# Audio tower on one core: a written-out order of work, early chunks in other banks, and TensorE spreading the last chunk's weights

## The diff under test

The list of steps of every engine is written out for all 16 chunks (no loop), in another order. Chunks 1 and 2 do their convolution and their first layer norm in `HID[1]` and `HID[0]`, and their transposes of x no longer wait for the chunk before to be done with `HEAD`. In the last chunk the odd experts use the two banks of `RING[0]` for hidden values and `HEAD` for the output. The last chunk's gate weights don't go through memory: eight matmuls with a matrix of picks spread `cwT` into `RING[1]`, and VectorE copies them to `cwb`, two experts a copy. The calls of `keep_warm` differ: beside the first, which stays at 20, they come to 86 matmuls before chunk 3 is under way and 51 after chunk 13 in the kernel before, and to 30 and 21 in the changed one. The diff, cut to the new functions, to TensorE's list of the first steps, and to its list of the last chunk:

```diff
-        def lnbank(i):
-            return RING[i - 1][1] if i else HEAD
+        def head_bank(c):
+            return [HEAD, HID[1], HID[0]][c] if c < 3 else HEAD
+
+        def lnbank(i, c):
+            return RING[i - 1][1] if i else head_bank(c)
+
+        def hidden_banks(e, c):
+            return ring[0] if c == NCH - 1 and e % 2 else hid
+
+        def out_bank(e, c):
+            return HEAD if c == NCH - 1 and e % 2 else YB
 
         hin = [cf, h1, h2]
         hin_ready = [cf_ready, h1_ready, h2_ready]
...
-            def cw_in(q, c):
-                landed = held(16 * (c + 1))
-                if q == 0:
-                    sp.wait_ge(cw_rows_in, landed)
-                for g in ((0, 1) if q == 0 else (q + 1,)):
-                    e0, e1 = WEIGHT_GROUPS[g]
-                    free = held(E * (c - 1) + e1) if not first(c) else 0
-                    reuse(sp, scaled, free)
-                    for p in range(2):
-                        sp.dma_start(cwb[rows(p), e0:e1, 0:width(c)],
-                                     cw_rows[p, bass.ds(c, 1), e0:e1, 0:width(c)].broadcast_to([D, e1 - e0, width(c)]))\
-                            .then_inc(cwb_in[g], 16)
+            def cw_in(g, c):
+                e0, e1 = WEIGHT_GROUPS[g]
+                if g == 0:
+                    sp.wait_ge(cw_rows_in, 16 * (c + 1))
+                if not first(c):
+                    sp.wait_ge(scaled, E * (c - 1) + e1)
+                for p in range(2):
+                    sp.dma_start(cwb[rows(p), e0:e1, 0:width(c)],
+                                 cw_rows[p, bass.ds(c, 1), e0:e1, 0:width(c)].broadcast_to([D, e1 - e0, width(c)]))\
+                        .then_inc(cwb_in[g], 16)
 
...
+            def expert_picks():
+                for p in range(2):
+                    pool.tensor_copy(pick[:, :, rows(p)],
+                                     ident[0:EP, p * E:(p + 1) * E].rearrange("k (e a) -> k e a", a=1).broadcast_to([EP, E, D]))\
+                        .then_inc(pick_ready, 1)
+
...
+            def weight_copy(q, c):
+                w = width(c)
+                dve.wait_ge(weights_spread, 2 * q + 2)
+                dve.tensor_copy(cwb[:, 2 * q:2 * q + 2, 0:w], ring[1][:, :, 0:w]).then_inc(weights_copied, 1)
+
             def scale(e, c):
                 w = width(c)
                 dve.wait_ge(y_done, E * c + e + 1)
-                dve.wait_ge(cwb_in[GROUP_OF[e]], 32 * (c + 1))
+                if c == NCH - 1:
+                    dve.wait_ge(weights_copied, e // 2 + 1)
+                else:
+                    dve.wait_ge(cwb_in[GROUP_OF[e]], 32 * (c + 1))
                 if e >= NYS or not first(c):
                     dve.wait_ge(added, E * c + e - NYS + 1)
-                dve.scalar_tensor_tensor(ys[e % NYS][:, 0:w], YB[:, 0:w], b2c[:, e:e + 1], cwb[:, e, 0:w], ALU.add, ALU.mult)\
+                dve.scalar_tensor_tensor(ys[e % NYS][:, 0:w], out_bank(e, c)[:, 0:w], b2c[:, e:e + 1], cwb[:, e, 0:w], ALU.add, ALU.mult)\
                     .then_inc(scaled, 1)
 
...
@@ -2196,9 +2518,13 @@
 
             def transpose_x(c):
                 pe.wait_ge(s_x, 16 * (c + 1))
-                reuse(pe, h0n_ready, c)
+                reuse(pe, h0n_ready, [0, 0, 0, 1][c] if c < 4 else c)
+                if c == 1:
+                    pe.wait_ge(vcol_ready, 1)
+                if c == 2:
+                    pe.wait_ge(layers_ready, 1)
                 for g in range(size(c)):
-                    mm = pe.transpose(HEAD[:, g * UI:(g + 1) * UI], xs[:, g, :], ident[0:UI, 0:UI])
+                    mm = pe.transpose(head_bank(c)[:, g * UI:(g + 1) * UI], xs[:, g, :], ident[0:UI, 0:UI])
                 mm.then_inc(xt_ready, 1)
 
             def conv(part, c):
...
             def gate(c):
                 if first(c):
                     pe.wait_ge(experts_ready, EXPERT_PARTS)
+                    pe.wait_ge(h0n_ready, 3)
                 pe.wait_ge(al_ready[2], c + 1)
                 reuse(pe, gelu_done, 2 * E * c)
                 for g in range(size(c)):
...
@@ -2305,11 +2632,19 @@
             def hidden(e, c):
                 if e == 0:
                     pe.wait_ge(lsh_ready, c + 1)
-                if e:
+                    if first(c):
+                        pe.wait_ge(h0n_ready, 2)
+                elif c == NCH - 1:
+                    if e == 1:
+                        pe.wait_ge(h1_ready, c + 1)
+                        pe.wait_ge(al_ready[1], c + 1)
+                    else:
+                        pe.wait_ge(gelu_done, 2 * E * c + 2 * (e - 1))
+                else:
                     pe.wait_ge(gelu_done, 2 * E * c + 2 * e)
                 for n, (w, v) in enumerate(((w1h, ah), (w1l, ah), (w1h, al))):
                     for p in range(2):
-                        mm = pe.matmul(HID[p][:, 0:width(c)], w[rows(p), e, :], v[2][rows(p), 0:width(c)],
+                        mm = pe.matmul(hidden_banks(e, c)[:, p, 0:width(c)], w[rows(p), e, :], v[2][rows(p), 0:width(c)],
                                        start=(n == 0), stop=(n == 2))
                         if n == 2:
                             mm.then_inc(hid_done, 1)
@@ -2317,14 +2652,30 @@
             def expert_out(e, c):
                 if e == 0:
                     pe.wait_ge(cwT_ready, c + 1)
+                elif c == NCH - 1:
+                    if e == 1:
+                        pe.wait_ge(h0n_ready, c + 1)
+                    else:
+                        pe.wait_ge(scaled, E * c + e - 1)
                 else:
                     pe.wait_ge(scaled, E * c + e)
                 if e == TOKENS_AT:
                     reuse(pe, acc_ready, c)
                 pe.wait_ge(gelu_done, 2 * E * c + 2 * e + 2)
                 for p in range(2):
-                    mm = pe.matmul(YB[rows(p), 0:width(c)], w2s[:, e, :], gl[e % NGL][:, half(p, c)], start=True, stop=True)
+                    mm = pe.matmul(out_bank(e, c)[rows(p), 0:width(c)], w2s[:, e, :], gl[e % NGL][:, half(p, c)], start=True, stop=True)
                 mm.then_inc(y_done, 1)
+
+            def weight_spread(e, c):
+                if e < 2:
+                    pe.wait_ge(cwT_ready, c + 1)
+                    pe.wait_ge(h2_ready, c + 1)
+                    pe.wait_ge(al_ready[2], c + 1)
+                else:
+                    pe.wait_ge(weights_copied, e // 2)
+                if e == 0:
+                    pe.wait_ge(pick_ready, 2)
+                pe.matmul(RING[1][e % 2][:, 0:width(c)], pick[:, e, :], cwT[:, 0:width(c)], start=True, stop=True).then_inc(weights_spread, 1)
 
...
                     mm = pe.transpose(YB[0:U, g * 128:(g + 1) * 128], yh[:, cols(g)], ident[:, :])
                 mm.then_inc(tok_done, 1)
 
+            tap_blocks(0)
             transpose_x(0)
-            tap_blocks(0)
             tap_blocks(1)
             tap_blocks(2)
             keep_warm(YB, 2)
             conv(0, 0)
             conv(1, 0)
+            vector_columns()
             conv(2, 0)
-            vector_columns()
+            transpose_x(1)
             center(0, 0)
-            keep_warm(YB, 9)
             time_weights()
             input_bias()
-            keep_warm(YB, 6)
+            conv(0, 1)
+            conv(1, 1)
             turn(0, 0)
-            keep_warm(YB, 5)
+            conv(2, 1)
+            project_in(0, 0, 0)
+            transpose_x(2)
             turn_hn(0)
-            keep_warm(YB, 2)
-            transpose_x(1)
-            project_in(0, 0, 0)
-            keep_warm(YB, 1)
-            conv(0, 1)
             project_in(0, 1, 0)
-            conv(1, 1)
-            conv(2, 1)
+            center(0, 1)
             project_states(0, 0, 0)
             project_states(0, 1, 0)
-            center(0, 1)
             project_dt(0, 0, 0)
             project_dt(0, 1, 0)
-            keep_warm(YB, 18)
+            conv(0, 2)
+            keep_warm(YB, 8)
             spread_states(0, 0)
+            conv(1, 2)
+            project_out(0, 0)
+            keep_warm(YB, 3)
+            center(1, 0)
+            transpose_x(3)
             turn(0, 1)
-            keep_warm(YB, 6)
-            project_out(0, 0)
-            turn_hn(1)
-            center(1, 0)
-            transpose_x(2)
-            keep_warm(YB, 7)
-            conv(0, 2)
+            conv(2, 2)
+            keep_warm(YB, 4)
             turn(1, 0)
-            conv(1, 2)
+            center(0, 2)
+            keep_warm(YB, 1)
             project_in(0, 0, 1)
             project_in(1, 0, 0)
-            conv(2, 2)
+            keep_warm(YB, 1)
+            project_in(0, 1, 1)
             project_in(1, 1, 0)
-            project_in(0, 1, 1)
-            center(0, 2)
+            project_states(0, 0, 1)
+            project_states(0, 1, 1)
             project_states(1, 0, 0)
             project_states(1, 1, 0)
+            project_dt(0, 0, 1)
+            project_dt(0, 1, 1)
             project_dt(1, 0, 0)
             project_dt(1, 1, 0)
```

(296 more changed lines are left out.)

1867 lines of the change are left out of this document (1027 added, 840 removed).

## The program it belongs to

```python
# 1. a convolution over 16 steps with an effective weight
w_eff = cos(phases) * w_real - sin(phases) * w_imag      # 64 x 64 x 16
h = conv1d_valid(x, w_eff)                               # 64 x 235 x 64
# 2. two state-space blocks on layernorm(h); each token is a sequence of length 1
for i in range(2):
    xn = layernorm(z) * ln_w + ln_b
    xs, gate = split(xn @ in_w + in_b)                   # 64 -> 2 x 128
    xc = silu(xs * conv_w[last tap] + conv_b)
    dt, Bm, Cm = split(xc @ xproj_w)                     # 16, 64, 64
    dt = softplus(dt @ dtproj_w + dtproj_b)
    y = (dt * xc * sum(Bm * Cm) + D_param * xc) * silu(gate)
    z = y @ out_w + out_b + z
h = h + z
# 3. eight experts on layernorm(h), weighted by the two largest gate probabilities
probs = softmax(hn @ gate_w + gate_b); cw = probs kept at its top 2, else 0
for e in range(8):
    acc += cw[:, e] * (gelu(hn @ W1[e] + b1[e]) @ W2[e] + b2[e])   # 64 -> 128 -> 64
out = h + acc
```

## The kernel as it stood

| | |
|---|---|
| median of three runs | 726.99 us (725.25 to 729.06) |
| the profiled execution: time, span | 723.76 us, 721.8 us |
| TensorE matmul busy | 693.0 us, 96% |
| VectorE, ScalarE, GpSimd busy | 466.6 us (65%), 484.8 us (67%), 391.4 us (54%) |
| granted TensorE clock, mean | 0.997 |
| DMA, mean | 69 GB/s |

### Its profile

How to read it: one execution, slowest core, us unless ns; L and a number is a source line. 1 busy time by engine, 2 the same in 40 slices (tenths; PEclk the granted TensorE clock), 3 DMA queues, 4 the chain that set the end, 5 groups by cost and what they waited for, 6 DMA issues and landing times. The chain is left out here.

```text
span 721.8 us, 12435 instructions
## 1 busy us (share of the span) xinstructions
PE 693.0 (96%) x4045; PEld 407.9 (57%) x4045; DVE 466.6 (65%) x884; ACT 484.8 (67%) x589; POOL 391.4 (54%) x295
## 2 busy tenths in 40 slices
PE   8889999999999999999999899999999999989897
PEld 7766655565555555565655454565655555445453
DVE  4443747677767768586756747677785858776532
ACT  1335486868868686868778495776868595878452
POOL 2233615656584647475582744666567636645624
PEclk9999999999999999999999999999999999999999
DMA  4100006031241505050412304142131403150423
GB/s 116 43 1 28 1 1 151 15 109 42 70 96 38 141 2 135 13 150 14 125 38 71 94 16 109 41 124 67 44 95 42 124 14 96 42 134 19 132 73 80
DMA packets 37505, 49.57 MB, mean 69 GB/s; under 512 B 5660, under 2 KB 31184, under 8 KB 37456
## 3 DMA queue, kind: packets, MB, share of 16 engines
q1 hardware_dynamic: 37374, 48.68, 25.6%
q10 hardware_dynamic: 82, 0.26, 0.2%
HBM read 36.86 MB, written 4.33 MB: 57 GB/s over the span
## 5 line engine op out<-in xcount | busy, mean ns | idle before, releaser
L951 ACT ACTIVATE gl<-hid,vcol 128x944 f32<-128x944 f32 x128 | 134.3, 1049 | 80.1 <-PE hid L2312 67.9
L2326 PE MATMUL ysum<-gl,w2s 128*64 128x472 f32 x512 | 129.0, 582 | 7.6 <-DVE ys L1692 7.0
L1692 DVE SCALAR_TENSOR_TENSOR ys<-ysum,vcol,cwb 128x472 f32<-128x472 f32 x128 | 90.2, 705 | 68.0 <-PE ysum L2326 48.8
L629 POOL TENSOR_TENSOR ya<-ys,ya 128x472 f32<-128x472 f32 x96 | 114.8, 1196 | 30.6 <-DVE ys L1692 24.4
L587 POOL TENSOR_TENSOR lnr<-lnve,nhalf 118x8 f32<-118x8 f32 x48 | 79.8, 1667 | 56.5 <-DVE lnve L1549 33.2
L597 POOL TENSOR_TENSOR u<-xc,u 128x944 f32<-128x944 f32 x32 | 70.9, 2220 | 65.0 <-ACT u L911 64.9
L602 POOL TENSOR_TENSOR bcl<-bcp,bch 128x472 fp32r<-128x472 f32 x32 | 40.5, 1271 | 77.8 <-ACT bch L935 77.8
L2312 PE MATMUL hid<-ah,w1h 64*128 64x472 f32 x256 | 59.5, 461 | 2.4 <-ACT gl L951 2.0
L2259 PE MATMUL ring<-xc,wdt 128*128 128x472 f32 x128 | 56.5, 575 | 0.5 <-DVE bcp L1586 0.4
L2253 PE MATMUL ring<-xc,xpw 128*64 128x472 f32 x256 | 56.4, 563 | 0.0
L2326 PEld LDWEIGHTS ysum<-gl,w2s 128*64 128x64 f32 x512 | 27.9, 135 | 49.1 <-issue 26.5
(11 more groups left out here) (215 smaller groups left out, 1440.1 us busy)
## 6 DMA issues: line engine op xcount, KB each, us to landing
cwb<-cw_rows SPq DMA_DIRECT2D x96, 236.0 KB, 4.8
cwb<-cw_rows SPq DMA_DIRECT2D x64, 118.0 KB, 3.1
xs<-in_x_dram SPq DMA_DIRECT2D x16, 250.0 KB
cfd<-cf SPq DMA_DIRECT2D x16, 236.0 KB, 2.6
h2d<-h SPq DMA_DIRECT2D x16, 236.0 KB, 2.4
out_dram<-acc SPq DMA_DIRECT2D x16, 234.0 KB
w1f<-in_L_ffn_W_dram SPq DMA_DIRECT2D x2, 256.0 KB
cw_rows<-cwT SPq DMA_DIRECT2D x16, 29.5 KB, 1.6
```

Of the source, the lines that this page charges most:

```text
L629: pool.tensor_tensor(dst[:, 0:w], ys[e % NYS][:, 0:w], src[:, 0:w], ALU.add)\
L951: act.activation(both(gl[e % NGL], c), pair(hid, c), ACT.Gelu, bias=b1c[:, e:e + 1]).then_inc(gelu_done, 2)
L1692: dve.scalar_tensor_tensor(ys[e % NYS][:, 0:w], YB[:, 0:w], b2c[:, e:e + 1], cwb[:, e, 0:w], ALU.add, ALU.mult)\
L2326: mm = pe.matmul(YB[rows(p), 0:width(c)], w2s[:, e, :], gl[e % NGL][:, half(p, c)], start=True, stop=True)
```

## Expected

The prediction took TensorE to bound the kernel, with gains only at the two ends: 727 us less 11 at the beginning and 5 at the end gave 711 us, with 703 to 721 in eight cases of ten.

## Timing with the edit

The kernel now needs 3.0% less time.

The changed kernel takes 706.0 us, the median of four runs (704.83 to 706.36), against 728.02 us (725.25 to 729.35) for the kernel before on the same chip: ratio 0.970, interval 0.9666 to 0.9733. The profiled execution took 705.84 us with a span of 703.9 us, 17.9 us shorter than the span of the profiled execution of before.

What follows compares the result with a forecast made beforehand.

Steps and rivals of the forecast that it cites:

- the two ends: Start and end of the kernel, where TensorE's busy time is partly filler: all the gain, 11 us and 5 us.
- The step that said the middle would give nothing: Middle of the kernel: TensorE busy 49.89 of 50 us, so no order of steps can give much there.
- The fillers' price: Start of the kernel: fillers fall from 86 to 30, 56 at 0.26 us each, 14.6 us.
- three quarters of it: Start: 11 us come back, as chunk 0's dependent chain stays as long and some fillers become real waits.
- The end: End of the kernel: 5 us gained; the last adding, transposing and storing stay.
- 7.8 us fewer of fillers: End of the kernel: the fillers there fall by 30, worth 7.8 us.
- a sooner start of the scaling: End: VectorE waits 6.47 and 1.87 us for gate weights; the first should be there about 3 us sooner.
- 4 us of spreads: End, on TensorE: eight spreads cost half of a 1.01 us pair each, 4 us.
- writing out the loop: Loop in the middle: writing it out alone should be worth about nothing.
- The forecast's strongest case against itself: All five engines: waits inside nearly full lists cost 1.5 us a chunk, 24 us over 16, ending at 735 us; slower 0.04.

## Review

### Why the prediction was right, and which steps missed

The forecast was 711 us with a range of 703 to 721 and faster at 0.92; the kernel takes 706.0 us against 728.02. The place of the gain was right for a good two thirds of it, the two ends (12.5 of the 17.9 us between the profiled executions). The step that said the middle would give nothing failed, and that its error and those at the ends have opposite signs, so that the sum stayed close, is luck.

**The main cause.** Filler matmuls at the beginning gave way to real work. The new order does the convolutions of chunks 1, 2 and 3 in the waits of chunk 0's dependent chain, each sooner than before. The fillers, with the waits behind them, fell from 34.8 to 19.5 us there, and when TensorE has done the first tenth of its real work, the changed kernel is at 89.0 us and the kernel before at 103.5. At 127 us it still leads by 9.1 us, half of the 17.9 in all; the middle and the end give 5.4 and 3.4. By medians on one chip, the kernel before written out took 721.85 us, with the new beginning 718.67, and with the new end as well 712.09; the changed order kept through chunk 1 was worth another 2.5 us by the ratios. So the beginning is 5.7 us there and not 9, and the shares depend on what stands behind it. Chunks 1 and 2 have banks of their own now and needn't wait for the one that chunk 0 holds; no run kept the new order with the old banks, so that the banks are what made it possible is argued and not shown. With all fillers but the first 20 taken out of the kernel before and nothing set in their place, the kernel took 736.96 us against 725.49, with TensorE at half clock for 67.3 us. So leaving fillers out isn't enough: work has to stand in their place.

**The fillers' price and the beginning.** The forecast took 0.26 us a filler and 56 fewer, 14.6 us, and three quarters of it, 11 us. The fillers fell by 15.3 us with the waits behind them, by 13.6 us by themselves, and 9.1 us were left at 127 us, 1.9 less than forecast. The forecast kept back a quarter because chunk 0's chain stays as long and some fillers would turn into waits. That reason was sound and too weak: the work brought forward is missing later. In the kernel before, 6.4 us of chunk 3's convolution bridge the wait for VectorE at 106 us; in the changed one TensorE waits 2.64 and 1.15 us at 100 us and then runs 3.4 us at half clock. With the new beginning alone, followed by the old order, only 3.2 us of the gain were left by the medians (718.67 us against 721.85 written out), as that order counts on the convolution there. Kept through chunk 1, the new order makes that good: 3.8 us by the traces.

**The end.** The forecast was 5 us: 7.8 us fewer of fillers and a sooner start of the scaling, against 4 us of spreads. The traces of before and after give 3.4 us (64.3 us against 60.9 for the last 34 us of real work); with the new end added to the new beginning, the traces give 4.4 and the medians 6.6 us. One term was mis-sized: the spread was priced at half of an expert's output pair, 0.5 us each and 4 us for eight, and it measured 7.3 us. The output pair has 64 columns of weights in each of its two matmuls, the spread 128, as has the matmul on `xc` and `wdt`, whose four records take 1.85 us like the spread's: this row was the one to take. The first scaling came 1.9 us sooner behind its weights (3.3 against 5.2 us), and not 3; of the 6.47 us that VectorE idled there before, only 5.2 lie behind the weights. The fillers' fall was sized well, 8.7 us by busy time against 7.8. Put back through memory, the last chunk's weights make 707.56 us on another chip, 1.6 us more than the changed kernel, and that run has a spell of 6.8 us at half clock in its end that the changed one hasn't; so the runs show no more than some 1.5 us for the spread, and that not surely. The rest of the end comes with the second pair of banks, its order, and the fewer fillers, which were not told apart.

**The middle.** The forecast said that no order could give much there, as TensorE was busy for 49.89 of 50 us, and that writing out the loop was worth about nothing. This step failed. The middle gave 5.4 us between the profiled executions: 1.7 us are a spell at half clock that the kernel before had at 400 us, the loop written out and nothing else is worth 1.9 us there (3.6 us in all by the medians, 721.85 against 725.49), and the changed order 1.1 to 2.0 us. The busy share was read from one stretch inside the loop; other stretches of the same trace were less full:

```profile
400.00:450.00 50.00, 47.01 (x261) 25.25 (x259) 31.68 (x60) 33.22 (x40) 29.36 (x22) 0.97 0.25 64
600.00:650.00 50.00, 47.07 (x274) 22.91 (x272) 38.50 (x65) 35.43 (x43) 28.96 (x22) 1.00 0.37 99
```

Nor does a full share mean that nothing can be won: TensorE's idle time in the middle hardly changed (10.2 and 9.8 us), and its busy time for the same matmuls fell by 5.0 us, of which 1.7 is the spell and 3.3 have no cause shown.

**The sum.** It came out 5 us too high. Between the profiled executions the beginning gave 1.9 and the end 1.6 us less than forecast and the middle 5.4 more, 17.9 in all against 16. The medians differ by 22.0 us, 4.1 more than the profiled spans do, since before's own profiled run (723.76 us) was quicker than all four that were timed beside the changed kernel (725.25 to 729.35); those 4.1 us have no place in the traces. And the forecast started from 727 us, 1 us below.

**The other side.** The forecast's strongest case against itself was that waits inside the nearly full lists of the other engines cost 1.5 us a chunk, 24 us in all. They did not come: the middle got shorter.

### What to carry to other kernels

A filler that keeps TensorE's clock up marks the places where work of later tiles would fit; price it by its records, and find what it would take (here a bank for each of two tiles) to put work there. Work brought forward is missing where it stood, so look for the wait that it used to cover, and keep a quarter or more of the gain back for it. Keep what the clock costs apart from what the waits cost, as a run without fillers changes both. Price a new matmul by a row with the same columns of weights and of data, and take a stretch's busy share from more than one window.

### What the runs showed of the hardware

Filler paid for itself: without 37.6 us of it the kernel got 11.5 us slower, with TensorE at half clock (1.2 GHz) for 67.3 us of the execution and not 4.3. Of those 67.3 us it was busy for 50.6, and the matmuls that were left took 19.7 us more than in the kernel before; half of the 67.3 would have been 33.6. Most spells began in or behind a wait, but no rule for them was found. After 2.64 and 1.15 us of waiting the clock fell at 104.8 us in the changed kernel, and after 1.68 us it fell at 400.1 us in the kernel before. After waits of 1.55 us at 624.0 and 1.17 us at 334 us it didn't fall in the changed kernel. At 22.8 us it fell there behind a row of small matmuls (1 to 128 columns) with a wait of 0.31 us, and not in the profiles of the four kernels with the same beginning.

The time of one and the same kernel goes with the granted clock of its run: before took 721.89 and 722.45 us at a mean clock of 1.000, and 730.03 and 731.06 us at 0.993 and 0.991. It isn't the clock alone, as another run took 727.03 us at 0.992. A spell of 3.4 us in which TensorE is busy costs 1.7 us, an estimate from the granted clock of 0.50, so two kernels that differ by 2 us are to be compared at the same clock.

A float32 matmul on 472 columns took 0.92 us with 128 columns of weights, even with only 16 rows of them (the spread), and a pair with 64 columns each 1.01 us for both.
